# Score columns by VectorE, low parts of W1 and W2 by GpSimd, six more dummies and a reordered tail

## What was changed

Wv is loaded as it is instead of transposed, and the 512 numbers of aw are loaded spread over all 128 partitions. VectorE multiplies Wv's rows with this row and sums along the row, which gives the score columns (and their negative) directly; the eight matmuls that did so are gone, with the copy behind them. The low parts of W1 and W2 are made by GpSimd instead of VectorE. The first half of the first graph's x is loaded from ScalarE's queue instead of SyncE's. There are 22 dummies instead of 16. In the tail the last graph's first two squares go ahead of the second half of the normalisation of the graph before.

```diff
-WARM_UP = 16
+WARM_UP = 22
...
-            sp.dma_start(xT_in[0][:, :, 0:HALF], xT_of[0, 0][:, :, 0:HALF]).then_inc(x0_loaded, 16)
             load_w(1, slice(0, D), w1_loaded)
             load_w(2, slice(D, WA), w2_loaded)
-            sp.dma_start(wvT[:, :, :], WvT).then_inc(v_loaded, 16)
+            sp.dma_start(wv[:, :, :], Wv.rearrange("(k p) d -> p k d", p=P)).then_inc(v_loaded, 16)
             load_w(0, slice(WA, WA + D), w_loaded)
...
+            for k, ready in enumerate((w1_hi_ready, w2_hi_ready)):
+                cols = slice(k * D, (k + 1) * D)
+                pool.wait_ge(ready, 1)
+                nc.gpsimd.tensor_tensor(w_lo[:, :, cols], w_raw[:, :, cols], w_hi[:, :, cols].bitcast(F32),
+                                        ALU.subtract).then_inc(w12_ready, 1)
...
-            pe.wait_ge(a_loaded, 16)
-            pe.wait_ge(v_loaded, 16)
-            for k in range(KB):
-                for e in range(KB):
-                    end = nc.tensor.matmul(ps_b[:, 1, 2 * k:2 * k + 2], wvT[:, e, k * P:(k + 1) * P],
-                                           a_bv_sb[:, e, 0:2], start=e == 0, stop=e == KB - 1)
-            end.then_inc(score_done, 1)
...
+            act.dma_start(xT_in[0][:, :, 0:HALF], xT_of[0, 0][:, :, 0:HALF]).then_inc(x0_loaded, 16)
+            act.dma_start(a_rows[:, :], a_row.to_broadcast([P, 2 * D])).then_inc(v_loaded, 16)
             act.dma_start(a_bv_sb[:, :, :], a_bv).then_inc(a_loaded, 16)
...
-            act.wait_ge(setup, 2)
+            act.wait_ge(setup, 2 * KB)
             act.wait_ge(w_loaded, 16)
             nc.scalar.activation(w_hi[:, :, WA:], w_raw[:, :, WA:], ACT.Copy).then_inc(w_hi_ready, 1)
...
             deviations(LOOPED, 0, 1)
-            normalise(LOOPED, 0, 1)
             act.wait_ge(mean_done, 4 * G - 2)
             act.wait_ge(stored[1], 16 * LAST)
             for b in range(2):
                 nc.scalar.activation(res[1][:, b, :], y[1][:, b, :], ACT.Square, bias=last_minus_mean[:, b:b + 1],
                                      accum_out=dev_sum[:, b:b + 1]).then_inc(dev_done, 1)
+            normalise(LOOPED, 0, 1)
...
             first_split(0)
-            dve.wait_ge(w1_hi_ready, 1)
-            low_w(slice(0, D))
-            dve.wait_ge(w2_hi_ready, 1)
-            low_w(slice(D, WA))
-            dve.wait_ge(score_done, 1)
-            for a, scale in enumerate((1.0, -1.0)):
-                nc.vector.tensor_scalar(w_raw[:, :, WA + D + a],
-                                        ps_b[:, 1, 0:2 * KB].rearrange("p (k a) -> p k a", a=2)[:, :, a], scale, None,
-                                        ALU.mult).then_inc(setup, 1)
+            dve.wait_ge(v_loaded, 32)
+            for a, sign in enumerate((1.0, -1.0)):
+                for k in range(KB):
+                    nc.vector.scalar_tensor_tensor(score_terms[:, KB * a + k, :], wv[:, k, :], sign, a_rows[:, a * D:(a + 1) * D],
+                                                   ALU.mult, ALU.mult,
+                                                   accum_out=w_raw[:, k, WA + D + a:WA + D + a + 1]).then_inc(setup, 1)
```

More of the change, by code:

```diff
@@ L37, with build @@
 PAR = 2
-WARM_UP = 16
+WARM_UP = 22
 SQUARE = 32
-def build(nc, xT, adjT, x, WvT, a_bv, Wk, bk, si_row, out):
+def build(nc, xT, adjT, x, Wv, a_row, a_bv, Wk, bk, si_row, out):
     G, N, D = x.shape
@@ L79, in build @@
         w_lo = sb("w_lo", [P, KB, WA + WB], F32R)
-        wvT = sb("wvT", [P, KB, D])
+        wv = sb("wv", [P, KB, D])
+        a_rows = sb("a_rows", [P, 2 * D])
+        score_terms = sb("score_terms", [P, 2 * KB, D])
         a_bv_sb = sb("a_bv_sb", [P, KB, 4])
@@ L145, in build @@
         ident_ready = sem("ident_ready")
-        score_done = sem("score_done")
         bias_done = sem("bias_done")
@@ L452, in _ @@
             w1, w2 = slice(0, D), slice(D, WA)
[L454 to L461, removed]
             pe.wait_ge(w1_hi_ready, 1)
             pe.wait_ge(xh_ready, 2)
-            first_high(w1, True)
+            for b, k, rows in first_blocks:
+                nc.tensor.matmul(ps_a[:, b, w1], xT_hi[0][:, k, rows], w_hi[:, k, w1], start=k == 0, stop=False)
             pe.wait_ge(x_split, 2)
-            first_low(w1)
-            pe.wait_ge(a_loaded, 16)
-            pe.wait_ge(v_loaded, 16)
-            for k in range(KB):
-                for e in range(KB):
-                    end = nc.tensor.matmul(ps_b[:, 1, 2 * k:2 * k + 2], wvT[:, e, k * P:(k + 1) * P],
-                                           a_bv_sb[:, e, 0:2], start=e == 0, stop=e == KB - 1)
-            end.then_inc(score_done, 1)
+            for b, k, rows in first_blocks:
+                nc.tensor.matmul(ps_a[:, b, w1], xT_lo[0][:, k, rows], w_hi[:, k, w1], start=False, stop=False)
             pe.wait_ge(w2_hi_ready, 1)
-            first_high(w2, False)
-            first_low(w2)
+            for b, k, rows in first_blocks:
+                nc.tensor.matmul(ps_a[:, b, w2], xT_hi[0][:, k, rows], w_hi[:, k, w2], start=False, stop=False)
+            for b, k, rows in first_blocks:
+                nc.tensor.matmul(ps_a[:, b, w2], xT_lo[0][:, k, rows], w_hi[:, k, w2], start=False, stop=False)
             pe.wait_ge(w12_ready, 2)
@@ L808, in low_w @@
                 nc.vector.tensor_tensor(w_lo[:, :, cols], w_raw[:, :, cols], w_hi[:, :, cols].bitcast(F32),
-                                        ALU.subtract).then_inc(w12_ready if cols.start < WA else w_ready, 1)
+                                        ALU.subtract).then_inc(w_ready, 1)
             def first_split(half):
@@ L842, in _ @@
             nc.vector.tensor_copy(bias_row[:, 0:WB], ps_b[:, 0, 0:WB]).then_inc(setup, 1)
-            dve.wait_ge(setup, 3)
+            dve.wait_ge(setup, 2 * KB + 1)
             g2_low(0, 0, 0)
@@ L993 @@
     adjT = np.ascontiguousarray(adj.reshape(G, P, NB, P, NB).transpose(0, 3, 4, 2, 1)).reshape(G, P, NB, N)
-    WvT = np.asarray(L0_gnn_Wv).T.reshape(KB, P, D).transpose(1, 0, 2)
     aw, bv = np.asarray(L0_gnn_aw).reshape(2, KB, P), np.asarray(L0_gnn_bv).reshape(1, KB, P)
@@ L998 @@
     a_bv[0, 0, 3] = np.asarray(L0_gnn_ab)[0]
-    arrays = {"xT": xT, "adjT": adjT, "x": x, "WvT": WvT, "a_bv": a_bv, "Wk": L0_gnn_Wk,
-              "bk": L0_gnn_bk}
+    arrays = {"xT": xT, "adjT": adjT, "x": x, "Wv": L0_gnn_Wv, "a_row": np.asarray(L0_gnn_aw).reshape(1, 2 * D), "a_bv": a_bv,
+              "Wk": L0_gnn_Wk, "bk": L0_gnn_bk}
     arrays = {k: np.ascontiguousarray(a) for k, a in arrays.items()}
```

## The computation

```python
Xw = X @ Wv + bv
sj = Xw @ aw[:d, 0]
si = Xw @ aw[d:, 0]
e = leaky_relu(sj[:, None, :] + si[:, :, None] + ab[0], 0.2)
alpha = A * exp(e)
transition = alpha / (sum(alpha, axis=-1) + 1e-12)
H = 0; Xk = X
for k in range(3):
    H = H + Xk @ Wk[k] + bk[k]
    Xk = einsum('bij,bjd->bid', transition, Xk)
out = layernorm(x + relu(H))
```

## The kernel as it stood

| what | before |
|---|---|
| median of 3 runs | 340.5 us (339.25 to 340.69) |
| profiled execution, its own time | 340.37 us |
| its span in the profile | 338.6 us |
| TensorE matmuls busy | 329.4 us (97%) |
| VectorE / ScalarE / GpSimd busy | 262.2 / 213.5 / 72.1 us |
| chain that ended last | TensorE 93%, every other 1% or less |
| granted TensorE clock, mean | 0.994 |

### One profiled run, no edit

One profiled execution on the slowest core, in us unless ns is written; L12 is line 12 of the kernel. 1 busy time (PEld: TensorE's weight loads), 2 busy tenths in 40 slices (PEclk: granted clock), 3 DMA queues, 4 the chain that ended last, 5 costly groups with the idle time before them and its releaser, 6 DMA issues.

```text
span 338.6 us, 7169 instructions
## 1 busy us (share of the span) xinstructions
PE 329.4 (97%) x2342; PEld 311.2 (92%) x2342; DVE 262.2 (77%) x623; ACT 213.5 (63%) x479; POOL 72.1 (21%) x139
## 2 busy tenths in 40 slices
PE   7999999999999999999999999999999999999991
PEld 7989999989999998999999899999989999898991
DVE  2476888969787796868879697886969789695974
ACT  3474638566585766659477574948657485765853
POOL 1202030402213031220402222040222204021232
PEclk9999999999999999999999999999999999999997
DMA  6816523443524254362335435154543414203013
GB/s 222 336 55 202 204 52 124 185 146 135 206 105 133 104 186 155 124 212 71 143 132 186 155 124 193 55 173 137 184 157 124 166 61 185 85 34 123 1 66 125
DMA packets 13488, 47.12 MB, mean 139 GB/s; under 512 B 1823, under 2 KB 3362, under 8 KB 11426
## 3 DMA queue, kind: packets, MB, share of 16 engines
q1 hardware_dynamic: 11170, 39.36, 34.4%
q10 hardware_dynamic: 2304, 7.61, 5.7%
HBM read 38.54 MB, written 8.42 MB: 139 GB/s over the span
## 4 chain that ended last, share of the span: by engine, by line
PE 93%; ACT 1%; POOL 1%; DMA 1%; issue 1%; DVE 1%; POOLq 0%; SPq 0%; DVEq 0%; ACTq 0%
PE ps_u L423 9%; PE ps_a L374 9%; PE ps_a L375 9%; PE ps_a L373 9%; PE ps_u L427 8%; PE ps_u L425 8%; PE ps_u L439 8%; PE ps_u L440 8%; PE ps_u L438 8%; PE ps_b L398 4%; PE ps_b L397 4%; PE ps_b L396 4%; DMA w_raw<-Wk_dram 1%; PE ps_a L456 1%; ACT res L597 1%
## 5 line engine op out<-in xcount | busy, mean ns | idle before, releaser
L440 PE MATMUL ps_u<-v_hi,al_lo 128*128 128x256 f32 x256 | 72.1, 282 | 0.0
L438 PE MATMUL ps_u<-v_hi,al_hi 128*128 128x256 f32 x256 | 72.0, 281 | 0.0
L439 PE MATMUL ps_u<-v_lo,al_hi 128*128 128x256 f32 x256 | 72.0, 281 | 0.0
L423 PE MATMUL ps_u<-g_hi,al_hi 128*128 128x258 f32 x240 | 68.2, 284 | 0.0
L427 PE MATMUL ps_u<-g_hi,al_lo 128*128 128x258 f32 x240 | 67.7, 282 | 0.0
L425 PE MATMUL ps_u<-g_lo,al_hi 128*128 128x256 f32 x240 | 67.5, 281 | 0.0
L556 ACT ACTIVATE g_hi<-ps_a 128x256 fp32r<-128x256 f32 x64 | 24.6, 385 | 52.1 <-PE ps_a L375 50.6
L752 DVE SCALAR_TENSOR_TENSOR alpha<-alpha,factors,adj_in 128x512 f32<-128x512 f32 x64 | 45.3, 749 | 12.9 <-ACT alpha L575 12.5
L374 PE MATMUL ps_a<-w_lo,xT_hi 128*128 128x512 f32 x124 | 49.2, 397 | 0.0
L373 PE MATMUL ps_a<-w_hi,xT_hi 128*128 128x512 f32 x124 | 49.1, 396 | 0.0
L375 PE MATMUL ps_a<-w_hi,xT_lo 128*128 128x512 f32 x124 | 49.0, 395 | 0.0
(11 more groups left out here) (106 smaller groups left out, 691.4 us busy)
## 6 DMA issues: line engine op xcount, KB each, us to landing
adj_in<-adjT_dram SPq DMA_DIRECT2D x16, 1024.0 KB, 4.8
x_in<-x_dram SPq DMA_DIRECT2D x16, 512.0 KB, 5.4
xT_in<-xT_dram SPq DMA_DIRECT2D x15, 512.0 KB, 6.0
out_dram<-res ACTq DMA_DIRECT2D x14, 512.0 KB, 2.7
si_wide<-si_row SPq DMA_DIRECT2D x15, 256.0 KB, 4.6
w_raw<-Wk_dram SPq DMA_DIRECT2D x3, 256.0 KB, 3.9
xT_in<-xT_dram SPq DMA_DIRECT2D x2, 256.0 KB, 4.7
out_dram<-res SPq DMA_DIRECT2D x1, 512.0 KB, 2.6
```

The source lines that it names most:

```text
L423: nc.tensor.matmul(bank[:, 0:U1], al_hi[u][:, j, cols], g2_hi[u][:, j, :], start=j == 0, stop=False)
L438: nc.tensor.matmul(bank, al_hi[u][:, j, cols], v_hi[u][:, j, :], start=j == 0, stop=False)
L439: nc.tensor.matmul(bank, al_hi[u][:, j, cols], v_lo[u][:, j, :], start=False, stop=False)
L440: end = nc.tensor.matmul(bank, al_lo[u][:, j, cols], v_hi[u][:, j, :], start=False, stop=j == NB - 1)
```

## On the chip

The kernel needs nearly the same time, 0.41% less.

The median went from 340.12 us (22 runs, 336.55 to 340.83) to 338.21 us (22 runs, 337.36 to 339.96); the ratio on record, which is not the quotient of the two medians, is 0.9959, 95% interval 0.9942 to 0.9975, so the kernel is faster by about 0.4%. The two profiled executions differ by more: spans of 338.6 and 335.7 us, own times 340.37 and 337.52. The traced execution of the changed kernel is one of its fastest; half of its runs took 338.5 us or more, and none of those was traced.

What follows compares the result with a forecast made beforehand. From about 13.4 us until the last blocks TensorE was taken as occupied without a stop, so only the start and tail could gain: 340.5 - 2.7 - 0.6 = 337.2 us, range 335.6 to 339.2.

Steps and rivals of the forecast that it cites:

- TensorE's level at the start: Start: 22 dummies close the 0.80 us idle, so TensorE runs at 2.4 GHz from the first products, not from 13.4 us.
- Taking the eight score matmuls off TensorE: Start, ahead of the steady stretch: the score product's 1.83 us of tiny matmuls on TensorE are gone.
- the size of the start: Before the steady stretch: it begins near 10.5 us instead of 13.4, of which 2.7 us was taken as gain.
- VectorE's chain: Sets the start: Wv and spread row at about 7.2 us, products 1.7, W0's rounding and low part about 1.4.
- VectorE's products: Start, score columns: four accumulated products of 0.43 us each, 1.7 us together.
- GpSimd's low parts: Start, low parts of W1 and W2: about 1.2 us each, W2's ending near 8.4 us, in time.
- The tail: End of kernel: last squares no longer stand behind a 1.09 us normalisation but still await their means; 0.6 us gained.
- the 4,100 columns ahead of 13.4 us: Start of the kernel before: some 4,100 columns in 4.00 us from 9.4, read as TensorE at 1.2 GHz.
- The way to the other side: Start: TensorE waits for W2 and W0, drops to 1.2 GHz, W0's products take 2.9 us longer; near 341.5 us, slower 0.05.

## Afterwards

### Why the prediction was right on the mechanism and too high on the size

The prediction was 337.2 us, a gain of 3.3 us or 1.0%: 2.7 at the start, because TensorE would reach its 2.4 GHz level early, and 0.6 in the tail. Measured were 338.21 us, 1.9 us less by the medians, 0.4% by the ratio.

- **The main cause, TensorE's level at the start: right.** In the trace of the kernel before, TensorE ran by its columns at 1.2 GHz until 13.4 us, in that of the changed one only until about 6. With six more dummies as the only edit to the kernel before, the span fell by 3.4 us (338.6 to 335.2) and the median from 340.49 to 337.59 us, ratio 0.9925: more than the whole change brings. The dummies are one way to it, and not the only one: the changed kernel with 16 took 338.39 us, and in its trace TensorE was at the higher level from about 6.4 us. There W1 came 1.7 us earlier and no tiny matmuls followed; which of the two did it was not separated.
- **Taking the eight score matmuls off TensorE, counted as part of the gain: wrong, it is a loss.** At the higher level the eight take about 1 us, not 1.83. With the score path alone put back as before, the changed kernel took 336.59 us, a gain of 3.6 us over the 340.17 us of the kernel before beside it, ratio 0.9905, and its span was 1.1 us shorter (334.6). The move hangs W0's high part on the load of Wv and four products of VectorE.
- **The step that failed is the size of the start.** The prediction let VectorE's chain begin the steady stretch near 10.5 us, with Wv and the spread row landing at 7.2, and took 2.7 us for it in every execution. In the trace Wv landed at 8.24 and the first product with W0 started at 11.17: 2.27 us gained. By the medians, less the tail's 0.61, the start gave only about 1.3 us (an estimate: 1.91 - 0.61). The first 0.43 us of what is missing lie in the late Wv. The estimate took the spread row for 256 KB at the usual rate; while it was in flight the engines moved 125 GB/s against 359 without it, and with its load left out Wv landed at 6.5, and the kernel took 336.71 us.
- **The larger part, 0.94 us, lies between one execution and the median.** The traced executions stand 2.85 us apart by their own times (340.37 and 337.52), the medians 1.91, for the prediction took one profiled start for the kernel. Of this 0.69 is the changed kernel's median above its trace, and 0.25 the kernel before's below its own: the one's runs reach up to 339.96 us, some of the other's lie as low as 336.55. The changed kernel's spread shrinks with the score path put back (six runs within 0.64 us), without the spread row's load (six within 0.35) and with ten dummies in the 1.19 us for which TensorE waits for VectorE (five within 0.60). So it points to that wait; but Wv's landing also moved the first product with W0 by 0.45 us from one trace to another, no upper run was traced, and what happens in those runs stays open.
- **The other terms held.** VectorE's products took 0.42 us each, 0.35 us from one to the next, so less than the 1.7 us put for four; GpSimd's low parts 1.29 us (1.2 estimated), W2's ending at 7.41 us, in time. The tail gave 0.61 us for 0.6.
- **Its arithmetic has slips that do not change the argument.** The chain's terms, 7.2, 1.7 and 1.4, come to 10.3 and not 10.5; from 13.4 to 10.5 it is 2.9 us, of which 2.7 were taken; the 4,100 columns ahead of 13.4 us leave out 516 of the bias product. The median of three runs, 340.5, from which it subtracted, became 340.12 with 22.
- **The way to the other side**, TensorE waiting and dropping back, did not show in the changed kernel's trace: after 1.19 us of idle its products with W0 still come 0.12 us apart. In some of its runs it may have: five of 22 show a mean granted clock of 0.988 to 0.990, but so low a clock stands in runs of the kernel before as well (0.985 to 0.989 in 13 of 25), without such an idle in its trace.

The Trainium skill, page "TensorE: Matmul & The Clock Gate", section "What's actually happening", says that the interval over which activity is judged runs freely and does not restart with the kernel, so that the rise comes after a different number of matmuls from run to run. The traces agree: the same 22 dummies, first on TensorE, took 5.06 us in the changed kernel, all at the lower level, and 4.61 us in the kernel before with 22 of them, where the rise came within them.

### What to carry to other kernels

Ask first which clock level a start runs at: work that seems costly there (1.83 us of tiny matmuls) shrinks by itself once TensorE is kept occupied, and moving it to another engine may then only add a dependency. Try each part of a bundled change alone; here one number in the old kernel brought more than the whole change, and another part cost 1.1 us of the span. When one profiled execution stands for a kernel, see first how far its runs spread.

### What the runs showed of the hardware

- A load that spreads one row of 2 KB over 128 partitions slowed the loads around it: between 5 and 6 us the DMA engines were 0.34 busy at 125 GB/s, without it 1.06 at 359, and the 256 KB of Wv landed 1.7 us later (8.24 against 6.50 us).
- VectorE's product of two SBUF tiles took 1.51 us instead of 0.41 while GpSimd subtracted two SBUF tiles; it ended 0.28 us after GpSimd's operation.
- The granted clock in the windows view read 1.00 even where matmuls of 256 columns came 0.22 us apart and not 0.12; at the start of these kernels only the spacing of the matmuls told the level.
